# Third layer's gates and experts reworked, layer statistics taken inside neighbouring stages

## The chip, the core and the metric

One core of one Trainium2 chip runs the whole program. The metric is device time in microseconds (us) for one execution; lower is better.

## The reference

Four layers work on x of 4 batches x 1024 tokens x 128 features. Each layer normalises x and adds an attention and a feed-forward part. What the change touches:

```python
    xn = _layernorm(x, axis=-1)
    x = x + _L2_attn_ref(xn, ...) + _L2_ffn_ref(xn, ...)
...
        logits = xt @ gate_w.T
        scores = jax.nn.softmax(logits, axis=-1)
        topk_w, topk_idx = jax.lax.top_k(scores, TOPK)
        topk_w = topk_w / (jnp.sum(topk_w, axis=-1, keepdims=True) + 1e-20)
...
        a = jax.nn.gelu(g, approximate=False) * xh * geglu_mult[:, None, :]
        yexp = jnp.einsum('etf,edf->etd', a, fc2_w) + fc2_b[:, None, :]
        y = jnp.einsum('etd,te->td', yexp, comb)
```

`_L2_ffn_ref`, the third layer's feed-forward part, has 15 routed experts, of which each token weighs 3, and one shared expert of double width: 17 units of 128 hidden features. A layernorm needs the mean and the variance of every token; the fourth layer normalises twice in a row, and once more ahead of its last MLP.

## The kernel before, in words

The program is a row of stages. Each builds its own instruction streams for the engines, and `pr.end()` (line 75) clears its semaphores and holds all engines at a barrier before the next one starts. x stays in SBUF as 32 tiles of 128 tokens x 128 features; a chunk is 4 tiles (512 tokens), and there are 8 chunks.

`statistics` (line 174) is a stage of its own, called five times: VectorE takes bn_stats and bn_aggr of the 4 tiles of a chunk (lines 201 and 210), copies means and variances, and when all 8 chunks are through ScalarE takes the root (line 248) and VectorE the reciprocal (line 225); with `twice` both happen a second time (lines 239 to 254). It runs after `out_project`, after the second layer's experts, after the third's, and with `of=pr.x1` after `l3_mix`.

`out_project` (line 1049) ends the first layer. SP and ACT queue loads of value sums and inverse denominators, two chunks ahead; per chunk VectorE multiplies and sums them (`mean`, lines 1143 to 1147), TensorE multiplies by the output weights (line 1177), and VectorE adds the result to x (`add`, line 1153).

`l2_attention` (line 1890) loops over the 4 batches. A batch normalises its 8 tiles, turns them, forms q, k, v and the gate logits, and then goes over 8 query tiles t and 2 heads. VectorE's list for a tile is: copy turned probabilities (`turn`, line 2011), take the next scores' maxima (`highest`, line 2001), the same for the second head, then `finish(t - 1)` (lines 2017 to 2022), which adds a tile's output to x. TensorE meanwhile transposes probabilities (line 2137), scores (line 2123), projects (line 2154), and sums values (`sum_values(t)`, line 2146, t + 1 products). TensorE's increment of `batch_done` at the end starts the next batch.

`top_gates` (line 1825) is a stage of single VectorE instructions over all 32 tiles at once (128 x 480 elements), three rounds of finding and striking the best gate.

`experts` (line 1344) starts by loading its weights on SP's queue (lines 1403 to 1408), then VectorE scales w2 (line 1426). Per unit and chunk TensorE makes two 512-column products (`first`, lines 1513 and 1515), ScalarE the GELU (line 1491), VectorE the gating product with the linear half (line 1435), TensorE four 128-column products by w2 (`second`, line 1525), and VectorE four weighted additions into sums (line 1452), each with its token's gate. GpSimd adds the finished sums to x (line 1417). `first` of unit i + 2 is issued behind `second` of unit i. Per chunk the gates are turned (line 1534) and the biases summed (line 1541).

`l3_mix` (line 2844) has the shape of `out_project`: `divide` (lines 2938 and 2942), two products, and `add` (line 2948) into a buffer that GpSimd then adds to x1 (line 2924).

`l0_experts` (line 1182) belongs to the first layer; there GpSimd already multiplies hidden values by gates spread over all partitions (line 1256), spread by SP's loads (line 1234).

## Time and profile before

| | |
|---|---|
| three runs | 2992.17, 2998.70, 2983.07 us (median 2992.17) |
| the profiled execution, its own time | 2986.31 us |
| its span, first to last instruction | 2984.6 us |
| TensorE busy | 80% of the span |
| VectorE busy | 65% |
| ScalarE busy | 34% |
| GpSimd busy | 39% |
| mean granted TensorE clock | 0.905 of full |

The profile names engines PE (TensorE matmul), PEld (TensorE weight load), DVE (VectorE), ACT (ScalarE), POOL (GpSimd) and SP (SyncE). Times are us unless marked ns; L1525 is line 1525 of the kernel. An idle time in brackets is that of the engine just before the row, with what ended it. An f32 matmul is listed as two instructions, and the duration of one overlaps the start of the next, so the cost of a matmul is read from start to start.

### The profile page before, as it was taken

What the parts mean: (1) busy time and instruction counts of PE and PEld (TensorE: products, weight loads), DVE (VectorE), ACT (ScalarE), POOL (GpSimd) and SP (SyncE); (2) the same over time, 40 slices, a digit from 0 to 9 for tenths busy, and PEclk for the clock granted to TensorE, in tenths of its full rate; (3) what the DMA queues carried; (4) which work ended last, traced back from release to release, by engine and by line L of the source; (5) the groups of instructions that cost most, each with busy time, mean ns of one, the idle gap of its engine ahead of it and who ended that gap; (6) DMA issues with size and microseconds to landing.
All of it is one profiled execution on the core that took longest, in us unless ns stands there. A gap on an engine that the chain in (4) does not pass through costs nothing. (4 is left out here: it accounts for less than half of the span.)

```text
span 2984.6 us, 57175 instructions
## 1 busy us (share of the span) xinstructions
PE 2374.0 (80%) x16697; PEld 1450.9 (49%) x16697; DVE 1951.8 (65%) x4943; ACT 999.9 (34%) x1746; POOL 1173.8 (39%) x1710
## 2 busy tenths in 40 slices
PE   3585999999999962869688858999947769999656
PEld 2352444444444422647466644666634447777435
DVE  5896666766667646435566664666658868888551
ACT  2321444444444430324222222222212225555322
POOL 3555888888888840000111100000005434444331
PEclk9796999999999985979799988999978769999879
DMA  2240111111111126000000000000002224444430
GB/s 67 67 114 27 44 45 45 43 43 42 45 45 43 41 62 157 1 15 0 23 1 0 0 12 34 0 0 0 1 12 69 66 91 152 149 151 150 124 96 28
DMA packets 101829, 157.10 MB, mean 53 GB/s; under 512 B 13527, under 2 KB 41230, under 8 KB 101230
## 3 DMA queue, kind: packets, MB, share of 16 engines
q1 hardware_dynamic: 95126, 145.30, 15.4%
q10 hardware_dynamic: 6624, 10.82, 1.3%
q8 instruction: 41, 0.67, 0.1%
q14 instruction: 38, 0.31, 0.0%
HBM read 99.59 MB, written 56.49 MB: 52 GB/s over the span
## 5 line engine op out<-in xcount | busy, mean ns | idle before, releaser
L720 POOL TENSOR_SCALAR one_hot<-places,slot 128x256 bf16<-128x256 f32 x512 | 461.6, 925 | 13.4 <-POOL slot L717 13.4
L808 DVE CUSTOM_DVE_ANT_0 masked_scores<-banks,band_mask 128x384 bf16<-128x384 f32 (+1 forms) x512 | 253.7, 523 | 195.7 <-PE banks L915 150.4
L1452 DVE SCALAR_TENSOR_TENSOR sums<-banks,gates_chunk,sums 128x128 f32<-128x128 f32 x800 | 224.0, 342 | 77.5 <-PE banks L1525 77.4
L1417 POOL TENSOR_TENSOR x<-x,sums 128x512 f32 x16 | 20.3, 1268 | 627.4 <-DVE sums L1452 627.4
L1513 PE MATMUL banks<-xn_turned,w 128*128 (+1 forms) x400 | 209.7, 607 | 63.7 <-DVE w L1426 42.7
L1525 PEld LDWEIGHTS banks<-w,hidden 128*128 128x128 f32 x1600 | 207.7, 192 | 91.2 <-issue 80.2
L1525 PE MATMUL banks<-w,hidden 128*128 128x128 f32 x1600 | 214.3, 277 | 5.7 <-DVE hidden L1435 4.3
L1435 DVE SCALAR_TENSOR_TENSOR hidden<-banks,b,gelu 128x512 f32<-128x512 f32 x136 | 102.0, 750 | 131.0 <-ACT gelu L1491 131.0
L2725 ACT ACTIVATE p_windowed<-banks 128x512 f32<-128x512 f32 (+1 forms) x256 | 146.0, 571 | 100.1 <-PE banks L2795 83.0
L972 PE MATMUL banks<-p_local,v_banded 128*32 128x384 f32 (+2 forms) x1280 | 177.1, 406 | 0.0
L1491 ACT ACTIVATE gelu<-banks,b 128x512 f32<-128x512 f32 x136 | 93.3, 686 | 218.7 <-PE banks L1515 216.3
L915 PE MATMUL banks<-k_stack,q_stack 72*128 72x384 bf16 (+1 forms) x512 | 143.9, 322 | 26.1 <-DVE q_stack L826 26.1
L2649 POOL TENSOR_SCALAR_AFFINE_SELECT p_windowed<-p_windowed 128x512 f32<-128x512 f32 x128 | 81.5, 636 | 205.9 <-ACT p_windowed L2725 205.9
L813 DVE TENSOR_REDUCE maxima<-banks 128x2 f32<-128x512 f32 x256 | 158.7, 681 | 0.3 <-PE banks L922 0.2
L863 ACT ACTIVATE p_local<-banks 128x768 f32<-128x768 f32 x128 | 96.9, 808 | 165.7 <-PE banks L955 165.7
L1515 PE MATMUL banks<-xn_turned,w 128*128 (+1 forms) x272 | 140.7, 599 | 0.0
L2769 PE MATMUL banks<-k_stack,q_stack 72*128 72x256 bf16 (+1 forms) x512 | 123.8, 272 | 14.6 <-DMA k_linear<-k_parts 14.6
L955 PE MATMUL banks<-q_stack,k_stack 102*128 102x384 bf16 (+1 forms) x512 | 120.5, 317 | 12.8 <-ACT p_top L846 12.2
L2771 PE MATMUL banks<-mask_by_query,ident_b 128*128 128x256 bf16 (+1 forms) x512 | 127.0, 272 | 0.0
L2818 PE MATMUL banks<-p_windowed,v_windowed 128*32 128x256 f32 (+1 forms) x1152 | 123.3, 346 | 2.8 <-POOL p_windowed L2652 2.3
L972 PE MATMUL banks<-p_top,v_selected 128*32 128x512 f32 x512 | 124.0, 606 | 1.4 <-POOL p_local L747 1.4
L846 ACT ACTIVATE p_top<-banks 128x1024 f32<-128x1024 f32 x128 | 124.2, 1021 | 1.7 <-PE banks L949 1.7
(411 smaller groups left out, 5436.1 us busy)
## 6 DMA issues: line engine op xcount, KB each, us to landing
head_sums<-sums SPq DMA_DIRECT2D x128, 256.0 KB, 2.0
q_stack<-q_parts SPq DMA_DIRECT2D x128, 144.0 KB
k_stack<-k_parts SPq DMA_DIRECT2D x128, 144.0 KB
value_sums<-head_sums SPq DMA_DIRECT2D x40, 256.0 KB, 4.4
inverses<-inverse_denominators ACTq DMA_DIRECT2D x40, 256.0 KB
q_linear<-q_parts SPq DMA_DIRECT2D x64, 144.0 KB
k_linear<-k_parts SPq DMA_DIRECT2D x64, 144.0 KB
gates_by_unit<-turned_gates SPq DMA_DIRECT2D x32, 256.0 KB
```

What stands on the lines that cost most here:

```text
L720: ins = pool.tensor_scalar(hot[u][:, t], places[:], slot8[:, t:t + 1], None, ALU.is_equal)
L808: v.tensor_tensor_reduce(out=seen[:, t, lo:hi], in0=query_ps(G_LOC[t])[:, lo:hi], in1=mask[:, lo:hi], scale=1.0, scalar=LOW, op0=ALU.add, ...
L813: v.reduce_max(mx[:, 1, t:t + 2], ps.rearrange("p (t k) -> p t k", t=2), AX).then_inc(reduced.sem, 1)
L846: ins = nc.scalar.activation(p_top[u][:, g - LG_TOP].rearrange("p (a t) -> p a t", a=2), ps, ACT.Exp, scale=SCALE)
L915: mm = pe.matmul(ps[:, lo:hi], qst[u][0:KQ, t * P:(t + 1) * P], kst[u][0:KQ, (t - 1) * P + lo:(t - 1) * P + hi], start=True, stop=True)
L972: mm = pe.matmul(out[:, lo * P:hi * P], w, x, start=start, stop=not start, skip_group_check=True)
L1452: ins = v.scalar_tensor_tensor(out=acc[:, u, t], in0=pr.ps[:, 4 + n % 2, t * D:(t + 1) * D], scalar=gc[:, u, t, e:e + 1], in1=acc[:, u, t] ...
L1513: mm = pe.matmul(h_ps(n), w1[:, i, 0:P], x, start=True, stop=True)
L1515: mm = pe.matmul(g_ps(n), w1[:, i, P:2 * P], x, start=True, stop=True)
L1525: mm = pe.matmul(pr.ps[:, 4 + n % 2, t * D:(t + 1) * D], hid[r, (u * NU + i) % 2, t * P:(t + 1) * P], w2[r, i], start=True, stop=True)
L2725: nc.scalar.activation(p_win[u % 2][:, 2 * g:2 * g + 2].rearrange("p t q -> p (t q)")[:, 0:w], key_ps(u, NT2 + g)[:, 0:w], ACT.Exp, scale= ...
L2771: mm = pe.matmul(s, pr.idb[:], mask_q[:, lo:], start=False, stop=True)
```

## The change

Three `statistics` stages and one `top_gates` stage go, `experts` is replaced for the third layer, and what they did moves.

1. A class `Statistics` holds per-chunk `take` (4 bn_stats) and `aggregate` (4 bn_aggr), then `root` and `finish`. It is used in `out_project`, in the third layer's experts (with the second normalisation) and in `l3_mix`; the three `statistics` stages behind them are removed. The one behind the second layer's experts and the very first stay.
2. The third layer's gates are worked out batch by batch inside `l2_attention`, in five pieces on VectorE behind `finish(t - 1)` at t = 3 to 7, with one exponential on ScalarE; TensorE turns them at the batch's end (8 transposes), ScalarE keeps them, SP stores them to DRAM, and after batch 0 loads chunk 0's gates spread over all partitions. The best three are found by one MAX8 and one MATCH_REPLACE8 per tile. `top_gates` for this layer is removed.
3. The experts' weights are loaded behind the attention's own weights on SP's queue, and GpSimd scales w2 behind its last batch.
4. `l2_experts` replaces `experts` for this layer, written out for all 136 units. The two shared units come first and have no gate. VectorE makes the gating product, GpSimd multiplies it by the spread gates (15 of 17 units), and TensorE makes one 512-column product by w2 per unit, which accumulates over the 17 units in PSUM, features on partitions. Per chunk one product adds the biases, ScalarE keeps the sum, four transposes turn it back, and VectorE adds it to x. SP loads the next chunk's spread gates (15 rows of 512 f32 to 128 partitions, 3.93 MB). The four weighted additions per unit are gone.

```diff
+
+class Statistics:
...
+    def take(self, v, k):
+
+        for t in range(CH):
+            ins = v.bn_stats(self.six[:, k * CH + t, :], self.of[:, k * CH + t, :])
+        ins.then_inc(self.taken, 1)
+
+    def aggregate(self, v, k):
+        v.wait_ge(self.taken, k + 1)
+        for t in range(CH):
+            ins = v.bn_aggr(self.mv[:, k * CH + t, :], self.six[:, k * CH + t, :])
+        ins.then_inc(self.aggregated, 1)
...
+    def load(self, sp, d, loaded):
+        for dst, src in ((self.w1, "_w1"), (self.b1, "_b1"), (self.w2, "_w2"), (self.b2, "_b2")):
+            sp.dma_start(dst[:], d[self.name + src]).then_inc(loaded, 16)
...
+                nc.scalar.preload_act_table(ACT.Sqrt)
+                st.root(nc.scalar)
...
+                def take(k):
+                    v.wait_ge(added, k + 1)
+                    st.take(v, k)
...
                 for k in range(2, NC):
                     mean(k)
+                    take(k - 2)
                     add(k - 1)
+                    st.aggregate(v, k - 2)
+                take(NC - 2)
                 add(NC - 1)
+                st.aggregate(v, NC - 2)
+                take(NC - 1)
+                st.aggregate(v, NC - 1)
+                st.finish(v)
...
+def l2_experts(pr):
...
+            def _(sp):
+                sp.wait_ge(m2.stored, B * 16)
+                for k in range(1, NC):
+                    if k >= 2:
+                        sp.wait_ge(gated, (k - 1) * NR)
+                    sp.dma_start(gb[k % 2][:], pr.gates_dram[0:NR, k * CW:(k + 1) * CW].unsqueeze(0)
+                                 .broadcast_to([P, NR, CW])).then_inc(spread[k % 2], 16)
...
+                for n in range(UNITS):
+                    if not routed(n):
+                    k = n // NE
+                    pool.wait_ge(spread[k % 2], (k // 2 + 1) * 16)
+                    pool.wait_ge(hid_ready, n + 1)
+                    if n >= HID:
+                        pool.wait_ge(y_part, n - HID + 1)
+                    pool.tensor_tensor(hidg[:, n % HID], hid[:, n % HID], gb[k % 2][:, n % NE - NS], ALU.mult)\
+                        .then_inc(gated, 1)
...
+                def gate_linear(n):
+
+                    v.wait_ge(gelu_done, n + 1)
+                    if n >= HID:
+                        if routed(n - HID):
+                            v.wait_ge(gated, routed_to(n - HID))
+                        if not routed(n):
+                            v.wait_ge(y_part, n - HID + 1)
+                    out = hid if routed(n) else hidg
+                    v.scalar_tensor_tensor(out=out[:, n % HID], in0=h_ps(n), scalar=b1[:, n % NE, 0:1],
+                                           in1=gel[:, n % 2], op0=ALU.add, op1=ALU.mult).then_inc(hid_ready, 1)
+
+                def add(k):
+                    v.wait_ge(y_back, k + 1)
+                    x = pr.X[:, k * CH:(k + 1) * CH, :]
+                    v.tensor_tensor(x, x, back_ps.rearrange("p (t d) -> p t d", d=D), ALU.add).then_inc(x_added, 1)
...
+                for n in range(UNITS):
+                    gate_linear(n)
+                    if n > NE:
+                        if n % NE == 6:
+                            add(n // NE - 1)
+                        elif n % NE == 8:
+                            take(n // NE - 1)
+                        elif n % NE == 10:
+                            st.aggregate(v, n // NE - 1)
+                add(NC - 1)
+                take(NC - 1)
+                st.aggregate(v, NC - 1)
+                st.finish(v, twice=True)
...
+                for n in range(UNITS):
+                    act.wait_ge(h_sum, n + 1)
+                    if n >= 2:
+                        act.wait_ge(hid_ready, n - 1)
+                    nc.scalar.activation(gel[:, n % 2], g_ps(n), ACT.Gelu, bias=b1[:, n % NE, 1:2])\
+                        .then_inc(gelu_done, 1)
+                    if n % NE == 2 and n > NE:
+                        keep(n // NE - 1)
+                keep(NC - 1)
+                nc.scalar.preload_act_table(ACT.Sqrt)
+                st.root(nc.scalar, twice=True)
...
+                def first(n):
+                    if n >= 2:
+                        pe.wait_ge(gelu_done, n - 1)
+                        pe.wait_ge(hid_ready, n - 1)
+                    x = pr.xt[:, n // NE * CW:(n // NE + 1) * CW]
+                    pe.matmul(h_ps(n), w1[:, n % NE, 0:P], x, start=True, stop=True)
+                    pe.matmul(g_ps(n), w1[:, n % NE, P:2 * P], x, start=True, stop=True).then_inc(h_sum, 1)
+
+                def second(n):
+                    k = n // NE
+                    if routed(n):
+                        pe.wait_ge(gated, routed_to(n))
+                    else:
+                        pe.wait_ge(hid_ready, n + 1)
+                    if n % NE == 0 and k >= 2:
+                        pe.wait_ge(y_kept, k - 1)
+                    pe.matmul(y_ps(k), w2[:, n % NE], hidg[:, n % HID], start=n % NE == 0, stop=False)\
+                        .then_inc(y_part, 1)
+
+                def sum_biases(k):
+                    pe.matmul(y_ps(k), b2[:], gt[:, k * CW:(k + 1) * CW], start=False, stop=True).then_inc(y_sum, 1)
+
+                def turn_back(k):
+                    pe.wait_ge(y_kept, k + 1)
+                    if k:
+                        pe.wait_ge(x_added, k)
+                    for t in range(CH):
+                        mm = pe.transpose(back_ps[:, t * P:(t + 1) * P], yt[:, k % 2, t * P:(t + 1) * P], pr.idf[:])
+                    mm.then_inc(y_back, 1)
+
+                first(0)
+                first(1)
+                for n in range(UNITS):
+                    if n + 2 < UNITS:
+                        first(n + 2)
+                    second(n)
+                    if n % NE == NE - 1:
+                        sum_biases(n // NE)
+                    if n % NE == 4 and n > NE:
+                        turn_back(n // NE - 1)
+                turn_back(NC - 1)
...
+                m2.load(sp, d, experts_loaded)
+                sp.dma_start(mult[:], d["m2_mult"]).then_inc(experts_loaded, 16)
+                for b in range(B):
+                    sp.wait_ge(gates_kept, 1 + 2 * (b + 1))
+                    sp.dma_start(pr.gates_dram[0:NE, b * N:(b + 1) * N], m2.gt[0:NE, b * N:(b + 1) * N])\
+                        .then_inc(m2.stored, 16)
+                    if b == 0:
+                        sp.wait_ge(m2.stored, 16)
+                        sp.dma_start(m2.gb0[:], pr.gates_dram[0:NE, 0:CW].unsqueeze(0).broadcast_to([P, NE, CW]))\
+                            .then_inc(m2.spread0, 16)
...
+                pool.wait_ge(experts_loaded, 5 * 16)
+                pool.tensor_tensor(m2.w2[:], m2.w2[:], bc(mult[:], D), ALU.mult)
...
+                def shift_logits(b, c):
+                    logits = pr.logits[:, ds(b * TPB, TPB), 0:NE]
+                    hold(v, pr.gate_v, r_taken, b * CB + CB)
+                    c.link(v.reduce_max(gm[:], logits, AX))
+                    v.sem_inc(pr.gate_v, 1)
+                    v.tensor_tensor(lg[:], logits, bc(gm[:], NE), ALU.subtract).then_inc(gate_shifted, 1)
...
+                def find(c):
+                    for t in range(TPB):
+                        c.step(v.max(best[:, t], gp[:, t]))
...
+                    for t in range(TPB):
+                        c.step(v.match_replace(left[:, t], best[:, t], gp[:, t], 0.0))
...
+                        if t == 3:
+                            shift_logits(b, c)
+                        elif t == 4:
+                            soften(b, c)
+                        elif t == 5:
+                            find(c)
+                        elif t == 6:
+                            strike(c)
+                        elif t == 7:
+                            weigh(b, c)
...
+                        if t == 3:
+                            hold(act, pr.gate_a, gate_shifted, b + 1)
+                            nc.scalar.activation(gp[:], lg[:], ACT.Exp).then_inc(gate_exped, 1)
+
+                    hold(act, pr.gate_a, gates_turned, b + 2)
+                    for half in range(2):
+                        nc.scalar.activation(m2.gt[:, ds(b * N + half * CW, CW)], pr.ps[0:ROWS, 4 + half], ACT.Copy)\
+                            .then_inc(gates_kept, 1)
...
+                def turn_gates(b):
+
+                    pe.wait_ge(gates_ready, b + 1)
+                    for t in range(TPB):
+                        mm = pe.transpose(pr.ps[0:ROWS, 4 + t // CH, t % CH * P:(t % CH + 1) * P], gs[:, t], pr.idf[:])
+                    mm.then_inc(gates_turned, 1)
...
                     project(TPB - 1)
+                    turn_gates(b)
                     pe.wait_ge(chunk_kept, b * CB + CB)
                     pe.sem_inc(batch_done, 1)
...
+                def take(k):
+                    v.wait_ge(kept, k + 1)
+                    st.take(v, k)
...
                 for k in range(2, NC):
                     divide(k)
+                    if k >= 4:
+                        take(k - 4)
                     add(k - 2)
+                    if k >= 4:
+                        st.aggregate(v, k - 4)
                 add(NC - 2)
+                take(NC - 4)
+                st.aggregate(v, NC - 4)
+                take(NC - 3)
                 add(NC - 1)
+                st.aggregate(v, NC - 3)
+                for k in (NC - 2, NC - 1):
+                    take(k)
+                    st.aggregate(v, k)
+                st.finish(v)
...
-        pr.gates_dram = nc.dram_tensor("turned_gates", (8, T), F32).ap()
+        pr.gates_dram = nc.dram_tensor("turned_gates", (17, T), F32).ap()
...
-        statistics(pr)
-        pr.end()
...
-        l2_attention(pr)
-        pr.end()
-        top_gates(pr, 15, 3, True)
-        pr.end()
-        experts(pr, "m2", 17, 128, True)
-        pr.end()
+        with ExitStack() as layer:
+            pr.m2 = ExpertWeights(pr, layer, "m2", 17, 2, 17)
+            l2_attention(pr)
+            pr.end()
+            l2_experts(pr)
+            pr.end()
...
-            statistics(pr, twice=True)
-            pr.end()
...
-            statistics(pr, of=pr.x1)
-            pr.end()
...
+    w1 = np.concatenate([g["L2_ffn_s_fc1_w"].reshape(2, 2, F, D).transpose(1, 0, 2, 3),
+                         g["L2_ffn_fc1_w"].reshape(15, 2, F, D)])
```

## Rows read from the trace of the kernel before

**Rows 1.** Stretches by stage: PE, PEld, DVE, ACT, POOL busy, clock, DMA share, GB/s

```profile
1100.00:1171.50 71.50, 16.57 (x64) 14.24 (x64) 40.75 (x37) 0.00 (x0) 9.80 (x8) 0.50 0.76 200
1171.50:1186.30 14.80, 0.00 (x0) 0.00 (x0) 10.65 (x82) 1.60 (x2) 0.00 (x0) 0.50 0.00 0
...
1467.00:1760.00 293.00, 253.36 (x1216) 174.53 (x1216) 176.58 (x392) 72.33 (x177) 35.36 (x32) 0.94 0.02 6
1760.00:1787.00 27.00, 0.00 (x0) 0.00 (x0) 21.86 (x37) 0.61 (x2) 0.00 (x0) 0.53 0.00 1
...
1802.00:2184.00 382.00, 374.20 (x1728) 234.88 (x1726) 242.82 (x680) 102.86 (x159) 10.15 (x8) 0.99 0.00 0
2184.00:2199.50 15.50, 0.00 (x0) 0.00 (x0) 11.38 (x85) 1.93 (x3) 0.00 (x0) 0.52 0.00 1
...
2877.00:2891.00 14.00, 0.00 (x0) 0.00 (x0) 10.65 (x82) 1.60 (x2) 0.00 (x0) 0.52 0.00 0
```

**Rows 2.** Timeline of TensorE within the third layer's experts

```profile
2000.42 1.02 PE L1513 MATMUL banks<-xn_turned,w 128*128 x2
2001.28 1.02 PE L1515 MATMUL banks<-xn_turned,w 128*128 x2
2002.13 0.60 PE L1534 MATMUL banks<-ident_f,gates_chunk 128*17 128x128 f32 x4
2002.57 1.06 PE L1525 MATMUL banks<-w,hidden 128*128 128x128 f32 x8
2003.46 1.02 PE L1513 MATMUL banks<-xn_turned,w 128*128 x2
```

**Rows 3.** Timeline at a batch's start, and at the experts' start and end

```profile
1547.45 1.11 PE L2094 MATMUL banks<-ident_f,xnc 128*128 128x128 f32 x4 [3.48 <-DVE xnc L1979]
1549.25 2.07 PE L2101 MATMUL banks<-chunk,wqk 128*128 128x512 f32 x2 [0.69 <-ACT chunk L2052]
...
1798.35 2.42 DVE L1426 TENSOR_TENSOR w<-w,mult 128x2176 f32<-128x2176 f32 x1 [12.27 <-DMA mult<-in_m_mult]
...
1800.88 2.04 PE L1513 MATMUL banks<-xn_turned,w 128*128 128x512 f32 x2 [42.71 <-DVE w L1426]
...
2180.07 1.16 PE L1525 MATMUL banks<-w,hidden 128*128 128x128 f32 x8 [0.72 <-DVE hidden L1435]
```

**Rows 4.** Timeline of a late unit; the first layer's gating group on GpSimd

```profile
2168.10 0.69 ACT L1491 ACTIVATE gelu<-banks,b 128x512 f32<-128x512 f32 x1 [1.92 <-PE banks L1515]
...
2168.82 0.75 DVE L1435 SCALAR_TENSOR_TENSOR hidden<-banks,b,gelu 128x512 f32<-128x512 f32 x1 [0.82 <-ACT gelu L1491]
...
L1256 POOL TENSOR_TENSOR hidden_gated<-hidden,gates_by_unit 128x512 f32<-128x512 f32 x32 | 40.4, 1265 | 59.7 <-ACT hidden L1297 29.9 <-DMA gates_by_unit<-turned_gates 29.8
```

**Rows 5.** Timeline of VectorE in the attention, and a wide instruction of top_gates

```profile
1513.61 0.89 DVE L2011 COPY prob_turned<-banks 128x512 f32<-128x512 f32 x2 [0.58 <-PE banks L2137]
...
1536.21 1.29 DVE L2011 COPY prob_turned<-banks 128x512 f32<-128x512 f32 x2 [1.48 <-PE banks L2137]
...
1538.85 0.15 DVE L2017 RECIPROCAL rec<-sums 128x2 f32<-128x2 f32 x1
...
1544.19 0.35 DVE L2022 SCALAR_TENSOR_TENSOR x<-banks,rec,x 128x128 f32 x1 [3.87 <-PE banks L2154]
...
1763.64 0.65 DVE L1862 TENSOR_REDUCE m<-lg 128x32 f32<-128x480 f32 x1
```

**Rows 6.** Timeline of VectorE near the end of out_project

```profile
1165.32 1.76 DVE L1143 TENSOR_TENSOR value_sums<-value_sums,inverses 128x1536 f32<-128x1536 f32 x1 [1.16 <-DMA value_sums<-head_sums]
...
1170.76 0.69 DVE L1153 TENSOR_TENSOR x<-x,banks 128x512 f32<-128x512 f32 x1 [1.64 <-PE banks L1177]
```

**Rows 7.** Timeline of VectorE in l3_mix

```profile
2857.24 1.58 DVE L2938 TENSOR_TENSOR value_sums<-value_sums,state_sums 128x512 f32<-128x512 f32 x1 [0.31 <-DMA value_sums<-head_sums]
...
2868.11 0.69 DVE L2938 TENSOR_TENSOR value_sums<-value_sums,state_sums 128x512 f32<-128x512 f32 x1 [1.40 <-DMA value_sums<-head_sums]
```

**Rows 8.** The first layer's experts as one stretch (columns as in group 1)

```profile
156.00:214.00 58.00, 53.91 (x296) 36.93 (x297) 56.70 (x70) 16.50 (x24) 32.85 (x26) 0.96 0.51 118
```

174 lines of the change are left out of this document (166 added, 8 removed).

## The prediction

> **What bounds the kernel now.** Read the stretches by stage first [rows 1]. In the third layer's experts TensorE is busy 374.20 of 382.00 us at full clock; VectorE, 242.82 us, waits beside it. In the attention ahead of them TensorE has 253.36 of 293.00 us. Between the two lie 27.0 us of `top_gates` and the weight loading, and behind them 15.5 us of `statistics`, in all of which TensorE does nothing. `out_project` and `l3_mix` each have such an idle stage behind them too, of 14.8 and 14.0 us; `out_project` itself waits for transfers (DMA share 0.76). So the program is a chain of stages, and a stage taken out whole is worth its length, less what its work costs where it goes.
>
> Then read the timeline of a unit, by starts and not by durations [rows 2]. The two wide products start 0.86 us apart, the eight entries of the narrow one take 0.89 us, and four transposes 0.44 us. A unit thus costs 0.86 + 0.86 + 0.89 = 2.61 us of TensorE. The durations (1.02 for a pair that occupies 0.86) overlap, and would promise more than there is.
>
> **The change part by part.** The sum is made on the profiled execution (2986.31 us, 1.7 us beyond its span), which lies 5.9 us under the median of the runs, 2992.17. Hand-overs: 14.8 us of the statistics stage less VectorE's 10.65 and ScalarE's 1.60 leave 2.55 us for two and some small waits, so I put one at 1 us, an estimate.
>
> *Statistics in out_project.* VectorE's work per chunk is at most 10.65 / 8 = 1.3 us [rows 1]. It falls into VectorE's waits for value sums, which late in the stage are 1.16 us and more [rows 6]; the transfers hide it. If a wait is too short, up to 0.2 us a chunk shows. What is left behind the last `add` is one and a half chunks' worth, 2.0 us, an addition pushed back by half a microsecond, and root, means and reciprocal, 0.7 us: 3.2 us. ScalarE's table load lies beside it. Gain 14.8 - 1 - 3.2 = 10.6 us, bounds 8 and 11.5.
>
> *Statistics in l3_mix.* The same, but the last `add` also waits behind two or three chunks' statistics on VectorE, 2 us more, and GpSimd's last addition waits for that `add`. Gain 14.0 - 1 - 3.2 - 2 = 7.8 us, bounds 4 and 10: at odd chunks VectorE's own wait is only some 0.3 us [rows 7], so slips there are likely.
>
> *The gap ahead of the experts.* TensorE's first product comes at 1800.88 [rows 3]. After the change weights, scaled w2 and gates are there before, and only the end of the attention grows: eight transposes (0.9 us), two ScalarE copies like those of 0.69 us, and the issue of a store; nobody else waits for that store until chunk 1. I put the first product 2.3 us behind 1760, at 1762.3: gain 38.6 us. Scaling w2 on GpSimd (2176 elements a partition against 512 in 1.265 us, so 5.4 us [rows 4]) hides behind the last batch, in which GpSimd has nothing left to do.
>
> *The experts.* Work by starts: 136 units x (0.86 + 0.86 + 0.86) = 350.9 us. The second product in one piece saves only 0.03 us a unit, since its columns are as many as before. Per chunk one product for biases and four transposes, 1.3 us, 10.4 in all, as now. At the start 2.5 us: after a hand-over with TensorE idle for 3.48 us a pair takes 2.07 us instead of 1.02, the lower level [rows 3, 2], and the gap here is about as long. At the end 1.3 us, for the last gated unit. Sum 365.1 us, against 2180.07 + 1.16 - 1800.88 = 380.35 now: gain 15.2 us. No wait ends in between: from the end of `first` to the hidden values ready it is 0.69 + 0.75 and gaps, 1.7 us [rows 4]; two units later TensorE asks for the buffer, 3.4 us on. GpSimd adds 1.27 us, 3.1 us on, wanted 5.2 us on. Statistics (1.3 us) and addition (0.69 us, [rows 6]) on VectorE fit into that slack, and GpSimd's 1.27 us into a unit's 2.58. Bounds of a unit 2.56 and 2.65 us: 3 us less to 10 us more.
>
> *The end of the experts.* Now 2181.2 to 2199.5, 18.3 us. After: a copy 0.7, transposes 0.44, addition 0.69, statistics 1.3, two roots 1.8, hand-over 1, small waits 0.4: 6.3 us. Gain 12.0 us.
>
> *Gates inside the attention.* No row shows these forms. A wide instruction of 480 elements takes 0.65 us and a tiny one 0.15 us [rows 5]; a quarter of the width lies near 0.28 us. Per batch: 0.56 (t = 3), 0.71 (t = 4), about 1.0 for eight MAX8, 1.9 for a memset and eight value loads and replacements, 1.2 (t = 7); 5.4 us in all. VectorE's waits behind `finish` grow with t, from 0.58 us before the copy that follows t = 3 to 1.48 us after t = 6, and 3.87 us at the end [rows 5]; only the striking overruns, by 0.4 us. The turning of the gates lies beside VectorE's last `finish`. ScalarE's new wait at a batch's end has only the next batch's copies behind it, which come after VectorE's normalising anyway; SP's new waits have only these gates' own transfers behind them, and chunk 0's spread load runs in batch 1, with the DMA engines idle (share 0.02 [rows 1]). I take 1 us a batch, 4 us lost. Bounds: nothing, and everything exposed, 4 x (5.4 + 0.4) = 23 us.
>
> *Weights behind the attention's own.* In `experts` the five loads kept VectorE waiting 12.27 us [rows 3]; now they stand behind seven loads that the attention needs, and no row shows which bytes go first. Bounds 0 and 5 us at the attention's start; I take 0, as they are issued last. By the Trainium skill (DMA: Bandwidth & Descriptors, "Queues, rings and completion order") descriptors of one ring are consumed in ring order, which gives 0 as well; were they shared evenly instead, the sum would be 2917 and not 2912.
>
> Sum: 10.6 + 7.8 + 38.6 + 15.2 + 12.0 - 4 = 80.2 us, so 2906.1 on the profiled execution and 2912 on the median.
>
> **The rivals.**
>
> *The attention pays (2931).* If VectorE's gate pieces and the turning lie on the path in every batch, 19 us more than I took: 2931. For it: the attention is already close-knit. Against: the waits above.
>
> *VectorE is slowed beside GpSimd (2928).* One addition of `l3_mix` took 1.58 us where its like took 0.69 [rows 7]; GpSimd was adding then. GpSimd is new beside every unit here. If the gating product went to 1.6 us, the slack of 3.4 us would still hold it, but not with an addition or statistics behind it: some 2 us a chunk, 16 us. Against: that addition reads two tensors from SBUF, the gating product one. The Trainium skill (GPSIMD Engine Reference, "Specifications") names contention with VectorE instructions of two SBUF inputs, which would spare it.
>
> *Slower: the spread gates come late (3050).* Each chunk needs 3.93 MB ahead of its first routed unit, on SP's queue into two buffers. It decides once a transfer takes longer than a chunk of 45.2 us; at 45.2 + 80.2 / 7 = 56.7 us (69 GB/s) the gain is gone, and at 60 GB/s a chunk takes 65 us: 2912 + 7 x 20 = 3050. For it: the first layer's gating did wait 29.8 us for such loads [rows 4]. Against: there they moved 118 GB/s with the engines busy 0.51 of the time [rows 8], so some 230 are to be had, 17 us a chunk.
>
> *No gain (about 2990).* The units written out, 136 in place of loops over two chunks, would have to cost 0.6 us of fetching each on TensorE. The first layer's 32 units are written out and show TensorE busy 53.91 of 58.00 us [rows 8].
>
> **How the numbers follow.** Forecast 0.80, attention 0.08, VectorE beside GpSimd 0.04, late gates 0.04, no gain 0.04. Within the forecast the bounds reach from 2894 (attention free, both statistics at their best, no lower clock, 6 us of drift between runs) to about 2930; the rivals that stay faster reach 2931, and drift 2942. So 2894 to 2942. About 0.5%, 15 us, can be told from no change: faster 0.92, same 0.04, slower 0.04.
>
> **What would show it.** Experts: starts of TensorE 0.86 us apart throughout, a chunk in 45.2 us, no wait of the second product for GpSimd. Attention: 73 to 75 us a batch, with VectorE's waits shorter and TensorE's not longer. `out_project` ends some 3 us behind its last addition. Wrong would be: a chunk of over 47 us, GpSimd waiting for a transfer, or TensorE waiting for VectorE's copies at t = 4 to 7.

## The result, and the profile after

The changed kernel takes 2902.98 us (median of four runs, 2896.68 to 2904.97), the kernel before 2992.14 (median of four beside it): a ratio of 0.970, 95% interval 0.967 to 0.973. Forecast were 2912, and 2894 to 2942. The profiled execution took 2902.32 us, its span 2900.6, so 84.0 us less span than before.

Stretches of the kernel after, as in [rows 1]; in order `out_project` (from the load of its output weights), the third layer's attention, the gap ahead of its experts, the experts from the first product to the last, their end, and `l3_mix`:

```profile
1104.35:1172.93 68.58, 16.57 (x64) 14.24 (x64) 49.54 (x103) 1.60 (x2) 9.80 (x9) 0.50 0.76 206
1451.24:1744.49 293.25, 256.23 (x1248) 176.90 (x1248) 194.01 (x533) 76.75 (x187) 39.14 (x33) 0.95 0.12 31
1744.49:1747.06 2.57, 0.00 (x0) 0.03 (x1) 0.00 (x1) 1.10 (x3) 0.00 (x0) 0.85 0.15 24
1747.06:2113.83 366.77, 365.53 (x859) 160.19 (x859) 113.70 (x200) 98.14 (x144) 151.95 (x120) 0.99 0.38 76
2113.83:2121.76 7.93, 2.17 (x7) 0.94 (x6) 3.21 (x14) 2.52 (x4) 0.00 (x0) 0.57 0.00 0
2736.95:2808.16 71.21, 30.95 (x96) 17.33 (x96) 40.25 (x100) 7.11 (x10) 10.12 (x8) 0.69 0.52 140
```

Compare lengths, not shares. The gap shrank from 41.6 us to 2.6, the experts from 380.4 to 366.8, their end from 18.5 to 7.9. The attention took in some 140 more VectorE instructions (194.01 us of work in place of 176.58) and grew by only 1.1 us. `out_project` is measured here from the load of its output weights, 4 to 5 us behind its first transfer, and `l3_mix` from its first transfer, both to the next stage's first transfer, so that a separate statistics stage counts: 81.7 to 68.6, and 78.1 to 71.2.

TensorE in the experts, against [rows 2]:

```profile
2094.14 1.02 PE L1800 MATMUL banks<-hidden_gated,m_w 128*128 128x512 f32 x2
2094.99 1.02 PE L1789 MATMUL banks<-xn_turned,m_w 128*128 128x512 f32 x2
2095.85 1.02 PE L1790 MATMUL banks<-xn_turned,m_w 128*128 128x512 f32 x2
2096.71 1.02 PE L1800 MATMUL banks<-hidden_gated,m_w 128*128 128x512 f32 x2
2097.57 1.02 PE L1789 MATMUL banks<-xn_turned,m_w 128*128 128x512 f32 x2
```

Starts lie 0.86 us apart without a break: from 2094.99 to 2097.57, a unit of 2.575 us in the mean of several, where [rows 2] has 2.61. Around a chunk's bias product they lie further apart:

```profile
1887.42 1.02 PE L1800 MATMUL banks<-hidden_gated,m_w 128*128 128x512 f32 x2
1888.38 1.12 PE L1804 MATMUL banks<-m_gates_turned,m_b 17*128 17x512 f32 x2
1889.43 1.13 PE L1789 MATMUL banks<-xn_turned,m_w 128*128 128x512 f32 x2
1890.39 1.02 PE L1790 MATMUL banks<-xn_turned,m_w 128*128 128x512 f32 x2
```

The second product waits for GpSimd once in 136 units, 1.24 us, at the very last one. The timeline from there to the next stage, against the end in [rows 3]:

```profile
2111.39 1.26 POOL L1719 TENSOR_TENSOR hidden_gated<-hidden,gates_by_unit 128x512 f32<-128x512 f32 x1 [1.31 <-issue]
2112.71 1.12 PE L1800 MATMUL banks<-hidden_gated,m_w 128*128 128x512 f32 x2 [1.24 <-POOL hidden_gated L1719]
2113.76 1.12 PE L1804 MATMUL banks<-m_gates_turned,m_b 17*128 17x512 f32 x2
2114.92 0.60 ACT L1768 ACTIVATE y_turned<-banks 128x512 f32<-128x512 f32 x1 [4.45 <-PE banks L1804]
2116.72 0.69 DVE L1739 TENSOR_TENSOR x<-x,banks 128x512 f32<-128x512 f32 x1 [5.46 <-PE banks L1811]
2117.45 0.87 DVE L286 BATCH_NORM_STATS2 six_statistics<-x 128x6 f32<-128x128 f32 x4
2120.38 0.35 DVE L314 RECIPROCAL inner_rstd<-std 128x32 f32<-128x32 f32 x1 [0.39 <-ACT std L301]
2121.76 0.35 SPq L2625 DMA_DIRECT2D wqk<-in_l_wqk  x1
```

The bias product, a copy, four transposes, the addition, the statistics and two roots follow the last gated unit one behind the other.

### The profile page after: what moved, and what is told of

Same layout as the page of the kernel before. It is cut to its first block and busy times, and to the rows that moved or that the text cites. A ratio compares the mean times of both kernels' runs of the same rounds, so it can differ in the third digit from the quotient of the medians.

```text
span 2900.6 us, 54348 instructions
## 1 busy us (share of the span) xinstructions
PE 2367.8 (82%) x15865; PEld 1376.3 (47%) x15865; DVE 1805.6 (62%) x4465; ACT 998.8 (34%) x1741; POOL 1320.7 (46%) x1823
## 5 line engine op out<-in xcount | busy, mean ns | idle before, releaser
L1733 DVE SCALAR_TENSOR_TENSOR hidden<-banks,m_b,gelu 128x512 f32<-128x512 f32 x120 | 90.0, 750 | 218.3 <-ACT gelu L1774 218.3
L1774 ACT ACTIVATE gelu<-banks,m_b 128x512 f32<-128x512 f32 x136 | 93.5, 687 | 265.3 <-PE banks L1790 265.3
L890 DVE TENSOR_REDUCE maxima<-banks 128x2 f32<-128x512 f32 x256 | 158.7, 681 | 0.3 <-PE banks L999 0.2
L1719 POOL TENSOR_TENSOR hidden_gated<-hidden,m_gates_by_unit 128x512 f32<-128x512 f32 x60 | 76.0, 1267 | 155.3 <-DVE hidden L1733 150.1
L1789 PE MATMUL banks<-xn_turned,m_w 128*128 128x512 f32 x272 | 141.6, 602 | 2.8 <-PEq L84 2.8
L1790 PE MATMUL banks<-xn_turned,m_w 128*128 128x512 f32 x272 | 140.2, 597 | 0.0
L1800 PE MATMUL banks<-hidden_gated,m_w 128*128 128x512 f32 x272 | 138.8, 593 | 1.2 <-POOL hidden_gated L1719 1.2
L1719 POOL TENSOR_TENSOR hidden_gated<-hidden,gates_by_unit 128x512 f32<-128x512 f32 x60 | 76.0, 1266 | 105.9 <-DVE hidden L1733 99.4
L3050 DVE TENSOR_REDUCE maxima<-banks 128x2 f32<-128x512 f32 x192 | 120.5, 678 | 2.6 <-PE banks L3143 2.4
```

Source lines behind the costliest of these rows:

```text
L890: v.reduce_max(mx[:, 1, t:t + 2], ps.rearrange("p (t k) -> p t k", t=2), AX).then_inc(reduced.sem, 1)
L1719: pool.tensor_tensor(hidg[:, n % HID], hid[:, n % HID], gb[k % 2][:, n % NE - NS], ALU.mult)\
L1789: pe.matmul(h_ps(n), w1[:, n % NE, 0:P], x, start=True, stop=True)
L1790: pe.matmul(g_ps(n), w1[:, n % NE, P:2 * P], x, start=True, stop=True).then_inc(h_sum, 1)
L1800: pe.matmul(y_ps(k), w2[:, n % NE], hidg[:, n % HID], start=n % NE == 0, stop=False)\
```

## The experiments

Stages drift between executions of the same code, so each price is read at its own stage as well as from the total. `out_project` lasted 68.6 to 71.4 us in the eleven profiles in which it is as in the changed kernel, `l3_mix` 66.8 to 72.2 in its eleven (middle values 70.9 and 68.9, both measured as above).

**One part undone: statistics of out_project as a stage again.**

```diff
                     mean(k)
-                    take(k - 2)
                     add(k - 1)
-                    st.aggregate(v, k - 2)
...
             out_project(pr, "wo0", "bo0")
             pr.end()
+        statistics(pr)
+        pr.end()
```

> The changed kernel with one part undone: the statistics behind out_project are a stage of their own again, and out_project's VectorE takes none. Changed kernel 2903. Theory (statistics lie in VectorE's waits for value sums; only hand-over and the work of the last chunks were on the path, 10.6 us): 2903 + 10.6 = 2914, with a stage of 14.8 us behind out_project and the value sums of the last chunks arriving as in the changed kernel, at the same distance from the stage's start. Rival 1 (the 13.1 us that lie between the two profiles at this place are all of the change: VectorE, taking statistics, also changes when the value sums come): 2916, with the last value sums some 1.7 us later again. Rival 2 (the statistics were hidden nowhere and the hand-over is all that was gained): 2905 to 2906.

Measured: 2913.15 us (ratio to before 0.975, 0.973 to 0.978), and 80.9 us for the stage, 10.1 over the middle of 70.9. The theory holds for the sum, but not all statistics are hidden. At the stage's end, from the end of the last product to the next stage's first transfer, it takes 15.7 us here and in the kernel before, and 4.0 in all eleven profiles with the change: 11.7 us less. Ahead of that, VectorE's last two multiplications by inverses start 3.7 us apart here. In ten of the eleven profiles it is 4.8, with a chunk's statistics in between, although the last value sums had landed 0.7 to 1.5 us earlier: 1.1 us that the transfers do not hide. Only in the profile of the changed kernel did that last multiplication wait for a transfer. It started 59.3 us after the load of the output weights, 60.7 in the kernel before; so the 13.1 us between these two profiles are the 11.7 and 1.4 of transfers that drift.

**One part undone: statistics of l3_mix as a stage again.** 
```diff
                     divide(k)
-                    if k >= 4:
-                        take(k - 4)
                     add(k - 2)
...
                 l3_mix(pr)
                 pr.end()
+            statistics(pr, of=pr.x1)
+            pr.end()
```

> The changed kernel with one part undone: the statistics behind l3_mix are a stage of their own again, and its VectorE takes none. Changed kernel 2903. Theory (7.8 us in the prediction; 6.9 between the two profiles): 2910 to 2911. From l3_mix's first transfer to l3_mlp's first transfer 78 us again in place of 71.2. Rival (taking statistics delays VectorE's divisions at the odd chunks, and what was gained is only part of what could be): the divisions of the last chunks come over 2 us earlier in this kernel than in the changed one; then l3_mix alone would be shorter by that much and the price of the separate stage under 14 us less 2 by it.

Measured: 2914.17 us (0.975, 0.973 to 0.977), stage 81.8 us. Against the changed kernel's profile that is 10.6 us, against the middle of 68.9 nearly 13; the kernel before, with the same code, had 78.1. At the stage's end the price can be read without this drift: from the end of the last product to the next stage's first transfer it takes 16.9 us here and in the kernel before, and 6.6 in all eleven profiles with the change: 10.3 us, more than the 7.8 of the prediction. The rival is not borne out: the last division ends 58.9 us after the stage's start here, 60.2 in the changed kernel and 56.2 to 61.6 in the others. The last addition, however, does wait behind statistics. TensorE and VectorE at the end of the stage in the changed kernel (the first row has the products of two chunks):

```profile
2799.45 2.10 PE L3398 MATMUL banks<-wo,mixed_turned 128*128 128x128 f32 x16
2802.42 0.84 DVE L286 BATCH_NORM_STATS2 six_statistics<-x 128x6 f32<-128x128 f32 x4
2803.17 0.67 DVE L3321 TENSOR_TENSOR mixed<-banks,bo 128x512 f32<-128x512 f32 x1
```

And with the statistics as a stage:

```profile
2801.76 2.10 PE L3378 MATMUL banks<-wo,mixed_turned 128*128 128x128 f32 x16
2803.97 0.69 DVE L3320 TENSOR_TENSOR mixed<-banks,bo 128x512 f32<-128x512 f32 x1 [0.35 <-PE banks L3378]
```

In the changed kernel the product ends at 2801.55 and the addition starts 1.62 us later, in which VectorE is never idle; here it is 0.11 us.

**One part undone: weights loaded at the experts' start.**

```diff
-                m2.load(sp, d, experts_loaded)
...
             def _(sp):
+                m2.load(sp, d, experts_loaded)
+                sp.dma_start(mult[:], d["m2_mult"]).then_inc(experts_loaded, 16)
                 sp.wait_ge(m2.stored, B * 16)
```

> The changed kernel with one part undone: the loads of the third layer's expert weights, and the scaling of w2 (on VectorE, as in the kernel before), stand at the start of the experts' stage again. Gates stay in the attention. Changed kernel 2903. Theory (the gap of 41.6 us before was 24 us of gates and their hand-over, and 15 us of loading and scaling, one behind the other): first product 12.3 + 2.5 = 15 us later, so 2918, and the attention ahead of it no shorter than 293.3 us (loads behind its own cost it nothing). Rival 1 (the loads do delay the attention's start, up to 5 us): the attention is shorter by up to 5 us here, and the total 2913. Rival 2 (most of the gap was the gates, and the loads overlap the spread gates now): under 5 us, 2908.

Measured: 2915.50 us (0.976, 0.974 to 0.978). The timeline of VectorE and TensorE in that gap:

```profile
1748.81 0.85 DVE L2368 SCALAR_TENSOR_TENSOR x<-banks,rec,x 128x128 f32 x2 [1.94 <-PE banks L2529]
1763.59 2.43 DVE L1752 TENSOR_TENSOR m_w<-m_w,mult 128x2176 f32<-128x2176 f32 x1 [11.28 <-DMA mult<-in_m_mult]
1766.16 2.04 PE L1797 MATMUL banks<-xn_turned,m_w 128*128 128x512 f32 x2 [16.70 <-DVE m_w L1752]
```

The wait of 11.28 and the scaling of 2.43 us stand one behind the other; the gap is 16.5 us in place of 2.6, so 13.9 of the 39.1 us are the loads, and 25 the gates' stage with its hand-over. The attention lasted 295.8 us here, not less than 293.3, so no price of the loads behind its own shows in its length. VectorE's first normalising starts 8.2 us after the attention's first transfer here, 8.0 in the kernel before, and 8.3 to 9.9 in the eleven profiles with those loads (middle 8.9); up to 1 us at this place is therefore not excluded.

**Same gates, no cover.**

```diff
-                        if t == 3:
-                            shift_logits(b, c)
...
                     finish(TPB - 1)
+                    shift_logits(b, c)
+                    soften(b, c)
+                    find(c)
+                    strike(c)
+                    weigh(b, c)
```

> The changed kernel with the same gate instructions at another place: all five pieces on VectorE, and ScalarE's exponential, come behind the last finish of a batch, where nothing covers them, and the turning of the gates behind them. Changed kernel 2903. Theory (in the changed kernel they lie in VectorE's waits): their own length shows, 0.7 + 1.1 + 0.7 + 1.5 + 1.8 us as read from the changed kernel's profile, 0.6 us for the exponential and two crossings, and about 1 us because the turning no longer lies beside the last finish: 7.4 us a batch, 30 us in all, 2933; the attention takes 323 us. Rival (a batch's first work waits for something else than the end of this chain, so the gates are cheap wherever they stand): under 2 us a batch, 2903 to 2911.

Measured: 2929.68 us (0.980, 0.978 to 0.982). From the attention's first transfer to the experts' first product it takes 327.9 us in place of 295.8, and of 297.1 to 298.9 in six other profiles with the changed kernel's attention: 29 to 32 us more where 30 were expected. The gates are not cheap by being small; where they stand hides them. Which waits they fill is seen between the kernels before and after; waits in the attention (total, times, longest us), VectorE's for turned probabilities before and after, then TensorE's for VectorE's copies before and after:

```profile
DVE prob_turned L2011 <- PE banks L2137: 22.8, 32, 1.5
DVE prob_turned L2353 <- PE banks L2508: 7.0, 20, 0.5
PE banks L2137 <- DVE prob_turned L2011: 1.4, 4, 0.3
PE banks L2508 <- DVE prob_turned L2353: 2.5, 4, 0.6
```

**Twice the spread gates.**

```diff
+                    sp.dma_start(other[:], pr.gates_dram[0:NR, k * CW:(k + 1) * CW].unsqueeze(0)
+                                 .broadcast_to([P, NR, CW])).then_inc(other_spread, 16)
                     sp.dma_start(gb[k % 2][:], pr.gates_dram[0:NR, k * CW:(k + 1) * CW].unsqueeze(0)
```

> The changed kernel with twice the bytes of spread gates: ahead of each chunk's spread load, on the same queue, the same 3.84 MB go into another buffer that nobody reads. Changed kernel 2903; one load lands in 25.1 to 25.3 us. Theory (the load is limited by its rate, so two take 50.3 us, which is more than a chunk's 45.46 us, and the queue then sets the chunk): chunks of 50.3 us once the first slack is used, some 4.8 us for six chunks, 25 to 30 us in all, 2930; GpSimd then waits for a transfer and TensorE's second product for GpSimd. Rival 1 (most of the 25 us is not rate, two loads overlap): second load landed in under 45 us, chunks of 45.46, 2903. Rival 2 (the bound shows earlier, since a load also slows what else runs): over 55 us a chunk, 2960 and more.

Measured: 2907.17 us in one run, chunks still 45.46 us, GpSimd waiting for no transfer. The time is the first rival's, but not by its reason. DMA issues of this kernel (KB each, median us to landing):

```profile
other_gates<-turned_gates SPq DMA_DIRECT2D x7, 3840.0 KB, 27.3
m_gates_by_unit<-turned_gates SPq DMA_DIRECT2D x4, 3840.0 KB, 49.0
```

Three of its chunks by stretches, columns as above:

```profile
1848.00:1893.50 45.50, 45.50 (x110) 20.01 (x109) 14.42 (x26) 12.21 (x19) 19.04 (x16) 1.00 0.97 172
1893.50:1939.00 45.50, 45.50 (x110) 20.02 (x109) 14.42 (x26) 12.21 (x19) 19.03 (x16) 1.00 0.86 174
1939.00:1984.40 45.40, 45.40 (x110) 19.92 (x109) 14.42 (x26) 12.11 (x19) 18.95 (x16) 1.00 0.82 174
```

The loads do not overlap (49.0 is not 27.3), but the second takes only 21.7 us: part of one load's 25 us is not rate. At 172 to 174 GB/s the engines keep up with a chunk. That left open what happens past this point:

**Two and a half times the spread gates.** 
```diff
+                    for rows in (slice(0, NR), slice(NR, NR + 8)):
+                        sp.dma_start(other[:, rows], pr.gates_dram[0:rows.stop - rows.start, k * CW:(k + 1) * CW]
...
                     sp.dma_start(gb[k % 2][:], pr.gates_dram[0:NR, k * CW:(k + 1) * CW].unsqueeze(0)
```

> The changed kernel with 38 rows of gates spread ahead of each chunk in place of 15 (15 and 8 of them into a buffer that nobody reads, ahead of the 15 that are used, on the same queue). Changed kernel 2903. With 30 rows the queue moved 172 GB/s, the DMA engines were busy 0.81 to 0.97 of each chunk and chunks stayed at 45.46 us. Theory (past that point the transfers set the chunk): 38 x 512 x 4 x 128 bytes = 9.96 MB, at 172 GB/s 57.9 us a chunk, so GpSimd waits for the transfer, TensorE for GpSimd, and seven chunks cost 12.4 us more each, less what the first ones still have in hand: 2903 + 80 = 2983, about where the whole gain is gone, as the prediction's rival had it for 56.7 us a chunk. Rival (the rate grows with more transfers under way, or the wait is covered by the two shared units of a chunk): under 50 us a chunk, under 2930.

Measured: 2974.47 us in one run; loads are issued 56.8 us apart in the mean (1799.16 to 2083.28, five steps), and the experts' stage lasts 68.8 us longer. Over these five steps the engines moved 171 to 183 GB/s at shares of 0.87 to 1.01. Waits of GpSimd in the experts (total, times, longest, us):

```profile
POOL hidden_gated L1727 <- DMA gates_by_unit<-turned_gates: 67.3, 4, 18.3
POOL hidden_gated L1727 <- DMA m_gates_by_unit<-turned_gates: 58.1, 3, 22.1
```

Waits of TensorE there:

```profile
PE banks L1808 <- POOL hidden_gated L1727: 57.3, 8, 12.2
```

This is the prediction's slower rival, made to happen: it decides where a chunk's load outlasts the chunk. At 56.8 us a chunk four fifths of the gain are gone; the prediction had put all of it at 56.7. In the changed kernel it is a factor of two away.

**An addition of two SBUF tensors beside GpSimd.**

```diff
                     gate_linear(n)
+                    v.tensor_tensor(beside[:, n % 2], pr.xt[:, 0:CW], pr.xt[:, CW:2 * CW], ALU.add)
```

> The changed kernel with one more instruction a unit on VectorE, whose result nobody reads: an addition of two 512-element f32 tensors from SBUF behind each gate product, beside GpSimd's multiplication. Changed kernel 2903; gate product 0.750 us there. Theory (VectorE is slowed beside GpSimd only in instructions with two SBUF tensors, as in one addition of l3_mix that took 1.58 us in place of 0.69; the gate product reads one from PSUM): gate product 0.750 us still, the new addition between 0.69 us and 1.6 us and over 0.9 us in the mean, VectorE's 0.75 + 1.6 at most still under a unit of 2.575 us, so 45.46 us a chunk and 2903. Rival 1 (the l3_mix row was something else, and nothing slows VectorE here): 0.69 us throughout. Rival 2 (a unit has no room for it, since GpSimd waits for VectorE's product and TensorE for both): a unit over 2.62 us, 2909 and more.

Measured: 2902.67 us in one run, chunks of 45.46 us. Groups of VectorE in the experts:

```profile
L1752 DVE TENSOR_TENSOR beside<-xn_turned 128x512 f32<-128x512 f32 x134 | 91.3, 681 | 0.0
L1735 DVE SCALAR_TENSOR_TENSOR hidden<-banks,m_b,gelu 128x512 f32<-128x512 f32 x118 | 88.6, 751 | 144.0 <-ACT gelu L1780 144.0
```

One of the two groups of GpSimd there:

```profile
L1721 POOL TENSOR_TENSOR hidden_gated<-hidden,m_gates_by_unit 128x512 f32<-128x512 f32 x60 | 95.5, 1592 | 136.1 <-DVE hidden L1735 132.2 <-issue 3.9
```

VectorE lost nothing, and GpSimd paid: 1.592 us in place of 1.267. That is neither theory nor rival, and the last section says why. The unit had room for it. The theory's first half is not tested by this: none of the 136 gate products lies beside a GpSimd instruction, here or in the changed kernel, since GpSimd multiplies what the gate product has just written and ends before the next one starts.

**Second product in four pieces.**

```diff
-                    pe.matmul(y_ps(k), w2[:, n % NE], hidg[:, n % HID], start=n % NE == 0, stop=False)\
+                    w = CW if n % NE == 0 else P
+                    for t in range(CW // w):
+                        mm = pe.matmul(y_ps(k)[:, t * w:(t + 1) * w], w2[:, n % NE], hidg[:, n % HID, t * w:(t + 1) * w],
```

> The changed kernel with the second product of a unit in four matmuls of 128 columns in place of one of 512 (but a chunk's first unit), the same weights and columns. Changed kernel 2903, a unit 2.575 us by starts. Theory (TensorE's time goes by columns, and each further entry costs little: 0.86 became 0.89 us in the kernel before, where eight entries stood in place of two): a unit 2.61 us, 4 us over the stage of 366.8 us. Rival (the split costs more, since each piece loads its weights again and they are the full 128 columns): 2.65 us a unit or over, 10 us. If the unit stays at 2.575 us, the 0.03 us of the prediction came from the weights' side (w2 as the moving operand) and not from the number of entries.

Measured: 2912.15 us in one run, 9 more than the changed kernel, which is the rival's price; but the stage grew by the theory's 3.9 us, with chunks of 46.02 us (1892.84 to 1938.86), so 0.56 us over 16 split units, 0.035 a unit. The rest lies in stages whose code is the same, 2.8 us in `out_project` and 2.9 in the attention. TensorE's timeline:

```profile
2022.57 1.05 PE L1802 MATMUL banks<-hidden_gated,m_w 128*128 128x128 f32 x8
2023.46 1.02 PE L1789 MATMUL banks<-xn_turned,m_w 128*128 128x512 f32 x2
2024.32 1.02 PE L1790 MATMUL banks<-xn_turned,m_w 128*128 128x512 f32 x2
2025.18 1.05 PE L1802 MATMUL banks<-hidden_gated,m_w 128*128 128x128 f32 x8
```

It has the eight entries and the 0.89 us of [rows 2] back, with the operands in their new places: the 0.03 us come from the number of entries.

**The same steps in the second layer.** Weights and rows loaded in the attention ahead, statistics taken in the experts, VectorE's chunks there written out.

```diff
+                        if k and e == 3:
+                            take(k - 1)
+                        elif k and e == 5:
+                            st.aggregate(v, k - 1)
...
-                chunks(v, part)
+                for k in range(NC):
+                    part(k, k % 2)
```

> The changed kernel with two of its steps also made in the second layer: expert weights and the two rows of the gates' stage are loaded during the attention ahead, and the statistics behind the experts are taken chunk by chunk in them. The same is computed. Changed kernel 2903. Theory (each wait at a stage's start and each stage behind is worth its length): rows 2.9 us (VectorE starts at 1285.99 where its stage began at 1283.0), weights 3.4 us (first product 6.0 us behind the gates' last instruction, 2.6 us in the third layer), statistics 16.7 us from the last addition to the next stage's start less some 5 us that stay: 18 us, 2885. Rival (VectorE there is busy 1.12 of each 1.75 us, so 1.25 us of statistics a chunk do not fit into one wait of 0.63 us and TensorE waits for it): 8 x 1.25 = 10 us less, 2895.

Measured: 2889.97 us (0.969, 0.965 to 0.972), 13 us less in place of 18. Yet the second layer itself did what was expected: from its first transfer to the third layer's 260.4 us in place of 278.3, 17.9 less, and TensorE waits for no statistics. The rest was given back in the third layer's attention, whose code is the same. VectorE there, at the first turn of its loop over batches:

```profile
1513.65 0.85 DVE L2375 SCALAR_TENSOR_TENSOR x<-banks,rec,x 128x128 f32 x2 [1.59 <-PE banks L2536]
1520.39 0.69 DVE L2329 TENSOR_TENSOR xnc<-x,mean 128x512 f32 x1 [5.89 <-issue]
```

It waits 5.9, 5.6 and 5.4 us at the three turns, for nothing that the profile shows; in the changed kernel 0.86, 0.82 and 0.81. The suspicion: where the loop lies in VectorE's program. Two kernels move it, by memsets of one element each ahead of it.

**That loop moved on, with and without the second layer's steps.**

```diff
+                for i in range(34):
+                    v.memset(pad[:, i:i + 1], 0.0)
                 v.wait_ge(loaded, 7 * 16)
```

> The kernel with the second layer's steps too (2890), with 34 one-element memsets more on VectorE ahead of the loop over batches of the third layer's attention, where it waits 8.7 us for loads. They move that loop 34 instructions on in VectorE's program, so that it begins 256 instructions behind where it begins in the changed kernel. Theory (VectorE's wait of 5.9, 5.6 and 5.4 us at the loop's turns, which the profile puts down to nothing, comes from where the loop lies in its program): those waits go back to some 0.85 us as in the changed kernel, 14.4 us less: 2875. Rival (it comes from something else that this kernel changed, such as other addresses of tiles or VectorE's earlier work): the waits stay, 2890.

> The changed kernel (2903) with 222 one-element memsets more on VectorE ahead of the loop over batches of the third layer's attention, and nothing else: the loop lies 222 instructions later in VectorE's program, as in the kernel with the second layer's steps. Theory (the place in the program alone makes the wait): waits of some 5.6 us at three turns of the loop, 14.4 us more, and some 4.5 us for memsets that outlast the wait for loads (222 x 0.06 us = 13.3, less 8.7): 2922. Rival: 2907 to 2908, with 0.85 us at the turns.

VectorE's timeline at the same turn, with 34 memsets and the second layer's steps:

```profile
1516.20 0.85 DVE L2378 SCALAR_TENSOR_TENSOR x<-banks,rec,x 128x128 f32 x2 [1.94 <-PE banks L2539]
1517.94 0.69 DVE L2332 TENSOR_TENSOR xnc<-x,mean 128x512 f32 x1 [0.89 <-DVE x L2378]
```

And with 222 memsets in the changed kernel:

```profile
1538.82 0.69 DVE L2321 TENSOR_TENSOR xnc<-x,mean 128x512 f32 x1 [3.36 <-issue]
1541.35 0.69 DVE L2324 TENSOR_TENSOR xnc<-xnc,rstd 128x512 f32<-128x512 f32 x1 [1.83 <-issue]
```

Instructions that compute nothing take the wait away in one kernel and bring it into the other, so the place in the program makes it. With 34 the turns wait 0.89, 0.85 and 0.85 us, the attention's stage is 14.2 us shorter, and the kernel takes 2879.18 us (0.963, 0.961 to 0.965; 2875 expected): the fastest of all, 24 us under the changed kernel. With 222 it takes 2910.76 (0.973, 0.971 to 0.975), 8 us more and not 19. Its turns wait 3.3 to 3.5 us and, at the next normalising instruction, 1.6 to 1.8 more: 5.0 to 5.2 together, close to the 5.4 to 5.9 expected, and the attention is 13.7 us longer than in the changed kernel's profile. The 4.5 us for memsets did not come, as all of them ended before the loads; the experts' stage was 3.5 us shorter, as it began without the lower clock (last section); the rest is drift in other stages. Why the wait falls into two parts stays open.

## Why the prediction was right, point by point

By stretch, between the two profiles: the gap 39.1 us (38.6 predicted), experts with their end 24.1 (27.2), `out_project` 13.1 (10.6), `l3_mix` 6.9 (7.8), the attention -1.1 (-4). That is 82.1 against 80.2; 1.9 more come from untouched stretches, of which one, `l3_attention`, lost 2.7 us at a granted clock of 0.96 in place of 0.97, with as many instructions. The sum was made on an execution 5.9 us under its median; the execution after lies 0.7 us under its own. These 5.2 and the 3.8 us by which the two executions differ beyond the sum are the 9 us between 2912 and 2902.98. Some of the agreement by stretch is luck: 1.4 us of `out_project`'s 13.1 are transfers that came earlier, and `l3_mix`'s 6.9 are 10.3 less 3.4 by which its last product ended later (64.6 us after the stage's start, 61.2 before). The terms listed for the lower bound add up to 2896 and not to 2894.

- *Gap.* Right in its size and its reason, by the undone loads and the uncovered gates: 25 us of gates, 13.9 of loads and scaling. Scaling on GpSimd took 3.8 us (5.4 taken) and lay inside the last batch.
- *Experts.* No wait in between, as said; unit 2.575 us as said, and its 0.03 us of saving shown by putting the entries back. Mis-sized was "1.3 us" a chunk for biases and transposes: 45.46 - 17 x 2.575 = 1.7 us, 3 us over eight chunks, which is what the stage and its end fall short by together. The transposes take their 0.44 us; the bias product makes its neighbours longer too: three products take 2.97 us by their starts (1887.42 to 1890.39, shown above) and not 2.58.
- *Statistics in out_project.* Right in its size: 10.1 us by the undone part. Its two halves are off in opposite ways: the stage's end is worth 11.7 us, and 1.1 us of statistics ahead of the last chunk shows, where "the transfers hide it" allowed 0.2 us a chunk. From the start of the last `add`, 1169.15, to the reciprocal's end it takes 2.9 us.
- *Statistics in l3_mix.* Right in its mechanism and mis-sized: 7.8 us taken, 10.3 measured at the stage's end. The last `add` does wait behind statistics, 1.5 us of the "2 us more" (1.62 less 0.11). What was taken too high is the work behind it, "1" and "3.2" us: from the end of GpSimd's last addition to the next stage's first transfer it takes 3.0 us, as the statistics of the last chunk but one run beside that addition; with the stage it takes 14.6, where 14.0 were taken.
- *Gates inside the attention.* Taken at 1 us a batch, measured 1.1 us in all between the profiles; over the other profiles with the loop at its place the attention lasts some 2 to 4 us longer than before. The cover is real: 29 to 32 us more without it. The striking does overrun, as said: TensorE's longest wait for a copy grew from 0.3 to 0.6 us, 1.1 us over the four batches. That TensorE waits there was named as a sign of being wrong; it was too small to matter. The pieces were sized well: eight MAX8 0.70 us (1.0 taken), striking 1.5 (1.9).
- *Weights behind the attention's own.* 0 taken, and none shown in the attention's length. By the Trainium skill (DMA: Bandwidth & Descriptors, "Queues, rings and completion order") one ring's descriptors are consumed in order; the attention that was no shorter without those loads agrees.
- *The late gates.* Their point of decision was right, the rate was not: "some 230 are to be had" from the first layer's share. The first layer's 118 GB/s at a share of 0.51 did not scale; where the loads set the pace the engines moved 171 to 183, and a load took 25 us, not 17. A chunk had room for two loads, so it did not matter.
- *VectorE beside GpSimd.* Rightly held improbable, but not for the reason given: the gate product took 0.750 us, yet none of the 136 lies beside a GpSimd instruction, so nothing could slow it. What did lie beside GpSimd there has one input from SBUF and was not slowed: seven additions to x, 0.68 us each, against 0.69 for the one alone.
- *No gain.* TensorE was busy 365.53 of 366.77 us over units that are written out; no fetching shows.

What no part of the prediction looked at is where VectorE's loop comes to lie. The change left it at a good place; 222 instructions further on would have cost part of the gain.

## What to carry to other kernels

A stage that leaves the main engine idle is worth its whole length, if its work finds waits elsewhere: read those waits one by one, put the work in pieces that fit them, and price the case without cover as the other bound. An engine's instruction stream counts too: after writing out a loop, or adding to one, compare the waits at the turns of every loop behind it, also in stages whose code is the same. For a transfer that is hidden, find the factor by which it may grow; here it was two.

## What the runs showed of the hardware

**Who starts first.** In `l3_mix` of the changed kernel GpSimd and VectorE meet. GpSimd's timeline:

```profile
2781.86 1.27 POOL L3297 TENSOR_TENSOR x<-x,mixed 128x512 f32<-128x512 f32 x1 [5.71 <-DVE mixed L3321]
```

VectorE's at the same time:

```profile
2781.98 1.69 DVE L3311 TENSOR_TENSOR value_sums<-value_sums,state_sums 128x512 f32<-128x512 f32 x1
```

GpSimd began first and took its usual 1.27 us; VectorE's addition, begun 0.12 us later, took 1.69 in place of 0.69 and ended 0.54 after it. In the experiment with the addition VectorE came first, and GpSimd was the one to lose 0.33 us. So of two such instructions, each VectorE one with two inputs from SBUF, the later one is held up, and the 1.58 us of [rows 7] tell nothing of VectorE's own speed: GpSimd's addition had begun 0.23 us ahead of it. The Trainium skill (SBUF — State Buffer, "Who interferes with whom") has contention there, an exclusive lock, and says that the order of issue decides who blocks. Who is held up agrees in both orders here. How long does not follow from it alone: GpSimd lost 0.33 us where VectorE's addition, begun 0.22 us ahead, had 0.46 left.

**A loop's place in the program.** 0.8 to 0.9 us, 5.0 to 5.2 (in two parts), or 5.4 to 5.9 us at a turn, for the same loop at different places. The Trainium skill (Runtime: NRT & Kernel Launch, "Instruction fetch mechanics") says that instructions come in blocks of 256 and that a taken branch out of the blocks held has to fetch. It agrees that the loop moved 256 instructions on (222 and 34, the count of the expectations) is as good as the unmoved one; how many blocks are held no run here shows.

**The clock behind a short gap.** TensorE's first product in the experts (two instructions) took 2.05 us in the changed kernel after 2.77 us idle, and the granted clock was 0.50, the lower level, over the first 6 us. It took 1.10 us, at a granted clock of 1.00, after 2.77 and 2.93 us idle in the three kernels with the second layer's steps or a moved loop. Over all kernels with the same experts their stage lasted 371.1 to 374.9 us, the shortest in those three. To the last gated product it is 366.8 us in the changed kernel and 363.9 in those three, so the lower level cost 2.8 us, where the prediction took 2.5. What decides stays open.
